# A routed FFN's token scatter: every transfer waits until the one two before it has landed

## What was changed

The one semaphore of the scatter becomes two, which take turns. Ahead of each of the 96 issues but the first two, GpSimd waits until the transfer two before it (the last on the same semaphore) has landed. SyncE and GpSimd wait for both semaphores at half the count where they waited for one at the full count.

```diff
-        row_even, row_odd, y_even, y_odd, scattered = sems(nc, c, "e_", "row_even row_odd y_even y_odd scattered")
+        row_even, row_odd, y_even, y_odd, scattered_even, scattered_odd = sems(
+            nc, c, "e_", "row_even row_odd y_even y_odd scattered_even scattered_odd")
+        scattered = [scattered_even, scattered_odd]
...
-            sp.wait_ge(scattered, NT * TOPK * 16)
+            for landed in scattered:
+                sp.wait_ge(landed, NT * TOPK // 2 * 16)
...
             for t in range(NT):
                 for k in range(TOPK):
+                    if t > 0 or k > 1:
+
+                        pool.wait_ge(scattered[k % 2], 16 * ((t * TOPK + k) // 2))
                     nc.gpsimd.indirect_dma_start(c.dram["d_sorted"], bass.IndirectOffsetOnAxis(ap=slots[:, t, k:k + 1], axis=0),
-                                                 hs[:, t, :], None).then_inc(scattered, 16)
+                                                 hs[:, t, :], None).then_inc(scattered[k % 2], 16)
...
-            pool.wait_ge(scattered, NT * TOPK * 16)
+            for landed in scattered:
+                pool.wait_ge(landed, NT * TOPK // 2 * 16)
```

## What the kernel has to compute

```python
x = x + L1_ffn(layernorm(x))

# L1_ffn: 32 experts, 6 of them for each token, picked in 2 of 4 groups
scores = sigmoid(x @ gate_w)
weights, selected_experts = top 6 of the masked scores, weights normalised
sort_idx = argsort(selected_experts.ravel())
xs = repeat(x, 6)[sort_idx]                       # rows sorted by expert
g = ragged_dot(xs, w_gate, group_sizes)           # [.., 512] @ [512, 352]
u = ragged_dot(xs, w_up, group_sizes)
d = ragged_dot(silu(g) * u, w_down, group_sizes)  # [.., 352] @ [352, 512]
out = d[unsort_idx].reshape(T, 6, 512)
expert_out = sum(out * weights[..., None], axis=1)
shared = silu(x @ sw_gate) * (x @ sw_up) @ sw_down   # inner width 704
return expert_out + shared
```

## Where the time went without the edit

| | |
|---|---|
| time, median of 3 | 2509.96 us |
| lowest to highest | 2503.49 to 2520.58 us |
| profiled execution, its own time | 2517.88 us |
| its span | 2516.1 us |
| TensorE busy | 2031.4 us (81%) |
| GpSimd busy | 1075.7 us (43%) |
| VectorE busy | 1124.0 us (45%) |
| share of the ending chain on the scatter's line | 4% |

### One profiled run, no edit

How to read it: one execution, slowest core, us unless ns; L and a number is a source line. 1 busy time by engine, 2 the same in 40 slices (tenths; PEclk the granted TensorE clock), 3 DMA queues, 4 the chain that set the end, 5 groups by cost and what they waited for, 6 DMA issues and landing times. The chain is left out here.

```text
span 2516.1 us, 34866 instructions
## 1 busy us (share of the span) xinstructions
PE 2031.4 (81%) x10592; PEld 1464.3 (58%) x10593; DVE 1124.0 (45%) x2087; ACT 544.3 (22%) x1155; POOL 1075.7 (43%) x558
## 2 busy tenths in 40 slices
PE   6925887969755889986459179999999999999973
PEld 3413443434322333333459169999999999999973
DVE  2573442057663667763453023333333333333466
ACT  3300222101102444440132011122111211112110
POOL 0000000003552555552005767767568787840265
PEclk9967997989975889998579589999999999999996
DMA  3052002221123333430133545555545555532476
GB/s 106 0 156 77 17 25 105 104 75 52 67 83 128 109 123 139 139 123 4 67 104 142 209 144 173 166 156 168 162 145 178 155 179 173 179 109 75 132 237 186
DMA packets 194361, 306.37 MB, mean 122 GB/s; under 512 B 16720, under 2 KB 95328, under 8 KB 194048
## 3 DMA queue, kind: packets, MB, share of 16 engines
q1 hardware_dynamic: 127584, 176.09, 21.9%
q10 hardware_dynamic: 51360, 79.19, 9.7%
q0 software_dynamic: 15360, 50.34, 6.0%
HBM read 192.31 MB, written 113.25 MB: 121 GB/s over the span
## 5 line engine op out<-in xcount | busy, mean ns | idle before, releaser
L2066 PE MATMUL psum<-e_gu_high,e_rowT_high 128*128 x1280 | 434.8, 341 | 9.8 <-DVE e_gu_low L1994 5.5
L2066 PE MATMUL psum<-e_gu_low,e_rowT_high 128*128 x1280 | 413.3, 325 | 0.0
L2066 PEld LDWEIGHTS psum<-e_gu_high,e_rowT_high 128*128 128x128 f32 x1280 | 244.1, 191 | 42.8 <-issue 38.4
L1875 ACT ACTIVATE e_silu<-psum 128x352 f32<-128x352 f32 x160 | 74.5, 466 | 858.8 <-PE psum L2071 858.8
L2071 PE MATMUL psum<-e_gu_high,e_rowT_low 128*128 x1280 | 257.8, 323 | 0.0
L2066 PEld LDWEIGHTS psum<-e_gu_low,e_rowT_high 128*128 128x128 f32 x1280 | 244.8, 191 | 3.3
L2071 PEld LDWEIGHTS psum<-e_gu_high,e_rowT_low 128*128 128x128 f32 x1280 | 215.6, 190 | 0.0
L1954 DVE TENSOR_TENSOR e_midT_low<-psum,e_midT_high 128x256 fp32r<-128x256 f32 x160 | 67.8, 424 | 323.0 <-ACT e_midT_high L1884 323.0
L2086 PE MATMUL psum<-e_d_high,e_midT_high 128*128 (+3 forms) x480 | 189.8, 395 | 1.0 <-ACT e_midT_high L1884 1.0
L2086 PE MATMUL psum<-e_d_low,e_midT_high 128*128 (+3 forms) x480 | 189.3, 394 | 0.0
L1969 DVE COPY e_y<-psum 128x512 f32<-128x512 f32 x128 | 88.5, 692 | 203.9 <-PE psum L2091 203.9
(11 more groups left out here) (330 smaller groups left out, 3711.4 us busy)
## 6 DMA issues: line engine op xcount, KB each, us to landing
d_sorted<-y_zeros SPq DMA_DIRECT2D x32, 1024.0 KB, 6.9
d_y<-e_y ACTq DMA_DIRECT2D x128, 256.0 KB, 3.2
e_row<-d_sorted ACTq DMA_DIRECT2D x126, 256.0 KB, 3.0
e_gu_in<-in_L_ffn_w_gate SPq DMA_DIRECT2D x32, 704.0 KB, 4.2
e_gu_in<-in_L_ffn_w_up SPq DMA_DIRECT2D x32, 704.0 KB, 5.6
e_d_in<-in_L_ffn_w_down SPq DMA_DIRECT2D x32, 512.0 KB, 4.1
e_d_in<-in_L_ffn_w_down SPq DMA_DIRECT2D x32, 192.0 KB, 4.8
X<-in_x SPq DMA_DIRECT2D x4, 1024.0 KB, 9.2
```

Source lines behind the costliest of these rows:

```text
L2066: nc.tensor.matmul(bank[:, 0:M].unsqueeze(1), rowT_high[par][:, k, :], w[:, bass.ds(buffer, 1), k, at:at + M], start=(k == 0 and part == 0 ...
```

## A guess before measuring

GpSimd's issues were taken to pace the scatter, which lies on the path setting the end. 0.43 us more per pair over 47 pairs is 20 us, 21 with wait instructions: 2510 + 21 = 2531 us, range 2512 to 2545.

## Timing with the edit

New time over old: 1.0091, so slower.

| | before | after |
|---|---|---|
| time, median of 10 | 2512.91 us | 2535.28 us |
| lowest to highest | 2503.49 to 2520.58 us | 2532.36 to 2539.08 us |
| ratio, 95% interval | | 1.0091 (1.0077 to 1.0105) |
| profiled span | 2516.1 us | 2533.8 us |
| scatter, start of first to start of last issue | 120.4 us | 141.5 us |

The kernel became 22.4 us slower. The two profiled executions are only 17.7 us apart, mainly because the one of before reached the scatter 2.7 us later (1339.1 against 1336.4 us). From the first issue on they can be compared directly. After the last issue of the scatter they take the same: 2516.1 - 1459.6 = 1056.5 us before and 2533.8 - 1477.9 = 1055.9 us after.

The account below looks back on a forecast made before the run.

Parts of the forecast that it names:

- The sum: Scatter on GpSimd: a pair takes 2.97 us in place of 2.54; 20 us over 47 pairs, 21 us with wait instructions.
- The 1 us for the instructions: Scatter on GpSimd: a little for the additional wait instructions, taking the added time from 20 us to 21 us.
- The step that every wait will be real, if short: Scatter's 94 added waits: a transfer lands at 2.7 us, the issue two later starts at 2.54 us, so each wait holds.
- The latency from a landing to the next issue: GpSimd in the scatter: 0.27 us from released wait to next indirect issue, formerly hidden in the gap, now follows the landing.
- The loss reaches the end one for one: Scatter to TensorE's first routed rows: TensorE idles 71.6 us there, so whatever lengthens the scatter enters the total in full.
- The rival in the prediction: Scatter: transfers land sooner, GpSimd prepares during waits; pair stays 2.54 us, time about 2508 us; no chance of its own given.

## Review

### Why the predicted slowdown came, and where its reasoning was off

The forecast was 2531 us, 21 us above before, in a range of 2512 to 2545 us; the kernel took 2535.28 us, 22.4 us above before. Of the 4.3 us between the two times, 2.9 us are the starting point: the forecast added to 2510 us, the median of three runs, and the median of ten was 2512.91 us. Only 1.4 us belong to the cost of the change.

- The main cause is that GpSimd's wait for the transfer two before ends later than the issues alone would come. A scatter transfer lands 2.71 us after its issue starts, and the next issue starts 0.27 us after that, 2.98 us for a pair; two issues with their gaps take 2.54 us. Over 47 pairs the scatter went from 120.4 to 141.5 us. With the waits taken out and the two semaphores kept, the kernel took 2513.28 us, ratio 0.9994 (0.9982 to 1.0006) to before.

- The sum had 0.43 us a pair and 20 us in all, plus about 1 us for the wait instructions. The gaps of the scatter add up to 50.3 us after and 29.0 us before, which is 0.45 us a pair, so the pair was right to 0.02 us. The 1 us for the instructions was wrong: with 93 waits on the transfer three before, each of which had landed by then, the gaps add up to 28.9 us, and the kernel took 2513.88 us, ratio 0.9996 (0.9985 to 1.0007). That the sum still met the scatter's 21.1 us is luck: 47 x 0.02 = 0.9 us too little for the pairs and 1 us too much for the instructions cancel.

- The step that every wait will be real, if short, was only half right, though the sum, which counts pairs, did not need it. Only one wait in two costs time. The first issue of a pair starts after a gap of 0.75 us, which moves the second one back too. The transfer that the second one waits for lands just as its gap begins, and it starts after 0.31 us, almost as if it had no wait. With the second wait of each pair taken out the time was 2535.92 us, ratio 1.0094 (1.0077 to 1.0111), the same loss.

- The latency from a landing to the next issue, 0.27 us, was read from a place in the kernel before where GpSimd waits for VectorE, and it held for a wait on a transfer to the hundredth. It matters because it comes behind the landing: a comparison of 2.71 us with 2.54 us alone would have given 47 x 0.17 = 8 us, well under half of what was measured. The Trainium skill ("DMA: Bandwidth & Descriptors", section "Anatomy of one DMA — SWDGE (gpsimd) path") says that a DMA engine does not wait on semaphores, and that the issuing sequencer waits before it dispatches. The trace agrees: in the chain 0.27 us stand between each landing and the start of the issue that waited for it.

- The loss reaches the end one for one. TensorE has run out of tiles and waits for the first routed rows, for 71.6 us before and 92.9 us after, 21.3 us more. With only one transfer in flight (a single run) it waited 233.9 us, and the profiled span grew by 163.2 us while the scatter grew by 283.0 - 120.4 = 162.6 us.

- The rival in the prediction was that transfers land sooner when fewer of them overlap and that GpSimd prepares the next issue while it waits. Neither happened: the median landing is 2.7 us with a little over two in flight, with two, and with one alone, and along the chain the 0.27 us come after each landing, with the issue behind it as long as ever, 955 ns with one in flight against 961 ns before. The same section of the Trainium skill gives about 2.0 us plus the bytes over 436 GB/s for one DMA issued by GpSimd; for 256 KB that is an estimate of 2.6 us, close to the 2.71 us of the trace.

- The 22.4 us between the medians are 1.3 us more than the scatter's own 21.1 us. The runs of before spread from 2503.49 to 2520.58 us, and the interval of the ratio is 19 to 26 us, so this rest is within the noise; whether it has a cause of its own is not shown.

### What to carry to other kernels

By these runs, a limit of N transfers in flight costs nothing as long as N issues take longer than one landing plus the issuing engine's reaction, its way from the landing to its next issue; where they take less, the limit sets the pace. Here 3 issues, 3 x 1.27 = 3.81 us, against 2.98 us were free; 2 issues, 2.54 us, against 2.98 us cost 0.44 us a pair; and 1 issue, 1.27 us, against 2.98 us cost 1.71 us each. The rule rests on a landing that took 2.7 us at every limit tried, which another kernel's need not do. Before adding such a limit, add the reaction time to the landing, and look at who waits for the last transfer of the series; where that is the engine that bounds the kernel, as TensorE is here, what each issue loses is multiplied by the number of issues.

### What the runs showed of the hardware that was not expected

- A wait instruction on GpSimd whose semaphore is already high enough hides in the gap between two indirect issues: 28.9 us of gaps with 93 such waits, 29.0 us with none.
- The landing of an indirect transfer of 128 rows of 2 KB from SBUF to DRAM did not change with its neighbours in these runs. The median was 2.7 us, with a longest of 2.9 us, whether the next issue came 1.27 or 2.98 us after it. With one in flight the DMA engines were busy for 23% of the stretch and moved 88 GB/s; in the kernel before, with a little over two in flight, they were busy for 53% and moved 207 GB/s. The windows show it (window and its length in us; busy time of PE, PEld, DVE, ACT and POOL; granted clock; DMA share; GB/s), first with one in flight, then for the kernel before:

```profile
1380.00:1600.00 220.00, 12.25 (x72) 10.98 (x70) 4.86 (x11) 2.62 (x8) 70.69 (x74) 0.53 0.23 88
```
```profile
1440.00:1462.00 22.00, 0.00 (x0) 0.00 (x0) 0.00 (x0) 0.00 (x0) 15.65 (x17) 0.50 0.53 207
```
